# A two-layer vision tower on one core: other lists of steps for four engines, and other warming products

### Which function is being tuned?

```python
h = tok(x, W)                      # 16 images, 36 patches each: 576 tokens x 768 -> 256
h = h + attn0(layernorm(h))        # latent attention, 16 heads of 16, causal, W_DKV, W_UK, W_UV, W_UQ, W_O
h = h + ffn0(layernorm(h))         # int8: rows of lhs and columns of rhs scaled by max|.|/127, rounded, multiplied
h = h + attn1(layernorm(h))        # one k/v head of 64 for 16 query heads, RoPE, causal, Wq, Wkv, Wo
h = h + ffn1(layernorm(h))         # x, gate_w, up_w, down_w and silu(gate)*up are rounded to FP4 in blocks of 16
                                   # with e4m3 scales, then multiplied
def fake_quant_nvfp4(x, global_scale):
    xb = x.reshape(sh[:-1] + (sh[-1] // 16, 16))
    amax = max(|xb|, -1)
    sc8 = clip(amax / 6 * global_scale, 0, 448).astype(float8_e4m3fn)
    dq = sc8 / global_scale
    return sign(xb) * FP4_VALS[digitize(clip(|xb| / dq, 0, 6), FP4_MIDS)] * dq
```

### What was edited?

The four lists are written anew, each with the same steps as before in another order, and `WARM` has other places and counts: 574 products in place of 474. What a step does is unchanged. The order of jobs over the four PSUM banks follows TensorE's list and so changes with it. Among the moves:

- `scores0.3` goes ahead of `pT0.0`, and `st1.0` follows `prob0.3` on VectorE.
- On TensorE `ctx1.0 ctx1.1 out1.0 out1.1` follow one another, after `scores1.2`.
- `gate.1` goes ahead of `scores1.3`, `gate.2` ahead of `out1.3`; on VectorE `hidden.1` goes ahead of `shift1.3`, `hidden.2` ahead of `st3.3`.

```diff
--- before.py
+++ after.py
@@ -129,49 +129,47 @@
 
 
 PE_ORDER = steps("""
-    embed.0 embed.3 embed.4 xn0.0 wmaxT.0 wmaxB.0 xn0.1 xn0.2 xn0.3 ckv.0 xn0.4 q0.0 k0.0 v0.0 scores0.0
-    scores0.1 wmaxT.1 ckv.1 v0.1 pT0.0 wmaxB.1 k0.1 q0.1 v0.2 scores0.2 v0.3 ctx0.0 rhsQ.0 pT0.1 out0.0 pT0.2
-    ctx0.1 ctx0.2 out0.1 out0.2 xn1.0 wT4.0 ffn0.0 scores0.3 xn1.1 xn2.0 ffn0.1 q1.0 xn1.2 xn2.1 qT1.0 k1.0
-    wmaxT.2 pT0.3 ffn0.2 q1.1 ctx0.3 xn2.2 k1.1 out0.3 out0.4 kT1.0 kT1.1 wmaxB.2 qT1.1 q1.2 wT4.1 wT4.2
-    scores1.0 xn1.3 wT4.3 k1.2 ffn0.3 qT1.2 kT1.2 v1.0 v1.1 scores1.1 pT1.0 xn2.3 ctx1.0 xn1.4 q1.3 k1.3 out1.0
-    qT1.3 kT1.3 ffn0.4 pT1.1 scores1.2 xn2.4 ctx1.1 k1.4 out1.1 q1.4 kT1.4 v1.2 v1.3 qT1.4 scores1.3 pT1.2 xn3.0
-    ctx1.2 gate.0 pT1.3 wT4.4 out1.2 wT4.5 ctx1.3 xn3.1 out1.3 out1.4 xn3.2 gate.1 gate.2 xn3.3 xn3.4 hidT.0
-    gate.3 gate.4 hidT.1 hidT.2 down.0 down.1 down.2 hidT.3 hidT.4 down.3 down.4
+    embed.0 embed.3 embed.4 xn0.0 wmaxT.0 xn0.1 xn0.2 wmaxB.0 ckv.0 q0.0 k0.0 v0.0 xn0.3 scores0.0 xn0.4
+    scores0.1 ckv.1 rhsQ.0 q0.1 wmaxT.1 wmaxB.1 k0.1 v0.1 wT4.0 wT4.1 scores0.2 scores0.3 pT0.0 pT0.1 ctx0.0
+    ctx0.1 v0.2 v0.3 out0.0 out0.1 pT0.2 pT0.3 ctx0.2 ctx0.3 out0.2 xn1.0 ffn0.0 out0.3 out0.4 xn1.1 xn2.0
+    ffn0.1 q1.0 xn1.2 xn2.1 k1.0 k1.1 xn1.3 ffn0.2 qT1.0 ffn0.3 q1.1 v1.0 kT1.0 kT1.1 wmaxT.2 xn2.2 xn2.3
+    wmaxB.2 qT1.1 q1.2 k1.2 k1.3 scores1.0 qT1.2 kT1.2 q1.3 scores1.1 xn1.4 qT1.3 kT1.3 v1.1 scores1.2 pT1.0
+    ffn0.4 pT1.1 ctx1.0 ctx1.1 out1.0 out1.1 v1.2 xn2.4 k1.4 kT1.4 pT1.2 wT4.2 wT4.3 q1.4 xn3.0 gate.0 xn3.1
+    qT1.4 ctx1.2 gate.1 scores1.3 out1.2 wT4.4 wT4.5 v1.3 pT1.3 ctx1.3 xn3.2 gate.2 out1.3 out1.4 hidT.0 hidT.1
+    xn3.3 xn3.4 gate.3 gate.4 hidT.2 down.0 down.1 down.2 hidT.3 hidT.4 down.3 down.4
 """)
 
 ACT_ORDER = steps("""
-    embed.0 embed.1 embed.2 nm0.0 nm0.1 embed.3 nm0.2 embed.4 xn0.0 xn0.1 nm0.3 xn0.2 nm0.4 xn0.3 ckv.0 xn0.4
-    q0.0 k0.0 rhsT.0 v0.0 exp0.0 ckv.1 v0.1 pT0.0 k0.1 q0.1 v0.2 exp0.1 v0.3 exp0.2 ctx0.0 rhsQ.0 pT0.1 pT0.2
-    nm1.0 ctx0.1 ctx0.2 ln1.0 xn1.0 wT4.0 nm1.1 nm1.2 ln1.1 nm2.0 xn1.1 xn2.0 exp0.3 ln1.2 xn1.2 nm2.1 xn2.1
-    qT1.0 pT0.3 nm2.2 ctx0.3 xn2.2 kT1.0 kT1.1 nm1.3 qT1.1 nm1.4 wT4.1 ln1.3 wT4.2 xn1.3 wT4.3 exp1.0 qT1.2
-    kT1.2 v1.0 v1.1 nm2.3 ln1.4 pT1.0 xn2.3 ctx1.0 xn1.4 exp1.1 qT1.3 kT1.3 pT1.1 nm2.4 xn2.4 ctx1.1 exp1.2
-    nm3.0 nm3.1 kT1.4 v1.2 qT1.4 v1.3 pT1.2 xn3.0 exp1.3 ctx1.2 gate.0 pT1.3 wT4.4 wT4.5 ctx1.3 xn3.1 nm3.2
-    xn3.2 gate.1 gate.2 nm3.3 nm3.4 xn3.3 xn3.4 hidT.0 gate.3 gate.4 hidT.1 hidT.2 hidT.3 hidT.4
+    embed.0 embed.1 embed.2 nm0.0 embed.3 nm0.1 nm0.2 embed.4 xn0.0 xn0.1 xn0.2 nm0.3 ckv.0 nm0.4 q0.0 k0.0
+    rhsT.0 xn0.3 xn0.4 v0.0 ckv.1 rhsQ.0 exp0.0 q0.1 exp0.1 k0.1 v0.1 wT4.0 wT4.1 pT0.0 pT0.1 exp0.2 ctx0.0
+    ctx0.1 exp0.3 v0.2 v0.3 pT0.2 pT0.3 nm1.0 nm1.1 ctx0.2 ctx0.3 ln1.0 xn1.0 nm1.2 ln1.1 xn1.1 nm2.0 xn2.0
+    nm1.3 nm1.4 ln1.2 ln1.3 xn1.2 nm2.1 xn2.1 xn1.3 qT1.0 nm2.2 v1.0 kT1.0 nm2.3 kT1.1 xn2.2 xn2.3 qT1.1 ln1.4
+    qT1.2 kT1.2 xn1.4 qT1.3 exp1.0 kT1.3 v1.1 exp1.1 pT1.0 pT1.1 ctx1.0 ctx1.1 exp1.2 nm2.4 v1.2 xn2.4 nm3.0
+    nm3.1 kT1.4 pT1.2 wT4.2 wT4.3 xn3.0 gate.0 xn3.1 qT1.4 ctx1.2 gate.1 wT4.4 exp1.3 wT4.5 nm3.2 v1.3 pT1.3
+    ctx1.3 xn3.2 gate.2 nm3.3 nm3.4 hidT.0 hidT.1 xn3.3 xn3.4 gate.3 gate.4 hidT.2 hidT.3 hidT.4
 """)
 
 DVE_ORDER = steps("""
-    st0.0 st0.1 st0.2 wmax.0 st0.3 wmaxT.0 st0.4 wmaxB.0 rhsT.0 wscale.0 wmax.1 wround.0 shift0.0 wmaxT.1
-    prob0.0 wround.1 wmaxB.1 shift0.1 wscale.1 deq.0 shift0.2 prob0.1 prob0.2 st1.0 wmax.2 ln1.0 st1.1 st1.2
-    st2.0 ln1.1 ln1.2 shift0.3 st2.1 q1.0 prob0.3 wmaxT.2 k1.0 wround.2 st2.2 q1.1 k1.1 st1.3 st1.4 wmaxB.2
-    wround.3 ln1.3 q1.2 ln1.4 shift1.0 k1.2 st2.3 prob1.0 wscale.2 deq.1 shift1.1 wround.4 q1.3 prob1.1 k1.3
-    st3.0 st2.4 shift1.2 prob1.2 wround.5 st3.1 k1.4 q1.4 ln3.0 shift1.3 prob1.3 hidden.0 st3.2 fp4.0 ln3.1
-    st3.3 st3.4 hidden.1 hidden.2 ln3.2 fp4.1 fp4.2 hidden.3 hidden.4 fp4.3 fp4.4 down.0 down.1 down.2 down.3
-    down.4
+    st0.0 st0.1 st0.2 wmax.0 st0.3 wmaxT.0 st0.4 wmaxB.0 rhsT.0 wscale.0 wmax.1 wround.0 shift0.0 shift0.1
+    wround.1 wmaxT.1 wmaxB.1 prob0.0 prob0.1 wscale.1 deq.0 shift0.2 shift0.3 prob0.2 prob0.3 st1.0 st1.1 wmax.2
+    wround.2 ln1.0 st1.2 ln1.1 st2.0 st1.3 st1.4 ln1.2 st2.1 ln1.3 q1.0 k1.0 k1.1 st2.2 st2.3 q1.1 wmaxT.2
+    wround.3 wmaxB.2 ln1.4 q1.2 k1.2 k1.3 wscale.2 q1.3 deq.1 shift1.0 shift1.1 prob1.0 prob1.1 st2.4 wround.4
+    shift1.2 wround.5 prob1.2 st3.0 st3.1 k1.4 ln3.0 q1.4 hidden.0 hidden.1 shift1.3 st3.2 prob1.3 ln3.1 fp4.0
+    hidden.2 st3.3 st3.4 fp4.1 ln3.2 fp4.2 hidden.3 hidden.4 fp4.3 fp4.4 down.0 down.1 down.2 down.3 down.4
 """)
 
 POOL_ORDER = steps("""
-    st0.0 st0.1 st0.2 st0.3 st0.4 late0.0 wmul.0 wadd.0 wmul.1 wadd.1 late0.1 st1.0 wmul.2 wmul.3 st1.1 st1.2
-    st2.0 st2.1 q1.0 st2.2 wadd.2 q1.1 st1.3 st1.4 wadd.3 q1.2 st2.3 wmul.4 q1.3 st2.4 wmul.5 st3.0 wadd.4
-    wadd.5 st3.1 q1.4 hidden.0 st3.2 st3.3 fp4.0 st3.4 hidden.1 hidden.2 fp4.1 fp4.2 hidden.3 hidden.4 fp4.3
-    fp4.4
+    st0.0 st0.1 st0.2 st0.3 st0.4 late0.0 wmul.0 wadd.0 wmul.1 wadd.1 late0.1 wmul.2 wmul.3 st1.0 st1.1 wadd.2
+    st1.2 st2.0 st1.3 st1.4 st2.1 q1.0 st2.2 st2.3 q1.1 wadd.3 q1.2 q1.3 wmul.4 wmul.5 wadd.4 wadd.5 st2.4 st3.0
+    st3.1 q1.4 hidden.0 hidden.1 st3.2 fp4.0 hidden.2 st3.3 st3.4 fp4.1 fp4.2 hidden.3 hidden.4 fp4.3 fp4.4
 """)
 
 
 WARM = {
-    ("start", 0): 100, ("xn0", 3): 13, ("scores0", 0): 9, ("pT0", 0): 11, ("k0", 1): 8, ("pT0", 1): 12,
-    ("xn1", 1): 24, ("xn2", 1): 18, ("scores1", 1): 9, ("ctx1", 0): 11, ("out1", 1): 9, ("qT1", 4): 21,
-    ("scores1", 3): 21, ("ctx1", 2): 13, ("out1", 3): 18, ("xn3", 3): 60, ("down", 1): 37, ("hidT", 3): 60,
-    ("hidT", 4): 20,
+    ("start", 0): 100, ("ckv", 0): 11, ("wmaxB", 1): 10, ("xn1", 0): 22, ("ffn0", 0): 8, ("xn2", 0): 28,
+    ("xn2", 1): 18, ("scores1", 2): 16, ("pT1", 1): 8, ("k1", 4): 14, ("kT1", 4): 9, ("xn3", 0): 16,
+    ("gate", 0): 8, ("pT1", 3): 46, ("ctx1", 3): 15, ("gate", 2): 10, ("hidT", 1): 60, ("xn3", 3): 60,
+    ("gate", 3): 8, ("down", 2): 27, ("hidT", 3): 60, ("hidT", 4): 20,
 }
```

### What does the profiler show before the change?

One profiled execution on the slowest core, in us unless ns is written; L12 is line 12 of the kernel. 1 busy time (PEld: TensorE's weight loads), 2 busy tenths in 40 slices (PEclk: granted clock), 3 DMA queues, 4 the chain that ended last, 5 costly groups with the idle time before them and its releaser, 6 DMA issues.

```text
span 192.2 us, 5486 instructions
## 1 busy us (share of the span) xinstructions
PE 160.7 (84%) x2301; PEld 113.6 (59%) x2301; DVE 142.6 (74%) x323; ACT 89.0 (46%) x213; POOL 78.4 (41%) x103
## 2 busy tenths in 40 slices
PE   7979899897986979999999999797999950095943
PEld 7758556565764464758757776673767440043842
DVE  0007897999988589788988639695858599999991
ACT  2114767788656163269760560349550440065021
POOL 2005546430394244993345094600160824044660
PEclk9999999999999799999999999999999997579999
DMA  3899920050000000000000000000000000000003
GB/s 109 312 427 418 416 91 3 15 210 3 0 3 5 0 3 0 0 3 3 3 2 0 3 3 0 3 5 0 0 3 0 0 3 2 0 0 0 3 18 105
DMA packets 3128, 10.47 MB, mean 54 GB/s; under 512 B 608, under 2 KB 1312, under 8 KB 2464
## 3 DMA queue, kind: packets, MB, share of 16 engines
q1 hardware_dynamic: 2816, 10.13, 13.6%
q10 hardware_dynamic: 288, 0.00, 0.1%
HBM read 9.54 MB, written 0.59 MB: 53 GB/s over the span
## 4 chain that ended last, share of the span: by engine, by line
PE 43%; DVE 27%; POOL 9%; DMA 6%; ACT 5%; issue 4%; SPq 3%; DVEq 0%
PE ring L910 13%; PE ring L930 9%; DMA wraw<-in_gate_w 6%; POOL wraw L441 3%; PE ring L1166 3%; PE S L1136 3%; DVE area_b L857 3%; DVE blk_h L676 2%; PE ring L1120 2%; POOL wq L451 2%; PE ring L903 2%; DVE wq L685 2%; PE ring L1171 2%; DVE wq L684 2%; ACT area_c L490 2%
## 5 line engine op out<-in xcount | busy, mean ns | idle before, releaser
L418 POOL TENSOR_SCALAR ve<-mv 128x1 f32<-128x1 f32 x20 | 4.9, 245 | 48.8 <-DVE mv L705 47.8
L919 PE MATMUL ring<-warm_b 128*128 128x72 bf16 x474 | 19.8, 203 | 3.0 <-DVE area_b L857 1.7
L919 PEld LDWEIGHTS ring<-warm_b 128*128 128x128 bf16 x474 | 18.1, 103 | 5.1 <-DVE area_b L857 1.9
L523 ACT ACTIVATE xn<-h,neg_mr,rstd 128x256 f32<-128x256 f32 x20 | 11.9, 601 | 17.3 <-POOL neg_mr L423 17.2
L462 POOL TENSOR_TENSOR area_b<-area_b,blk_h 128x1024 f32<-128x1024 f32 (+1 forms) x5 | 9.1, 1820 | 25.7 <-DVE blk_h L673 25.7
L930 PE MATMUL ring<-w_b_s,xnT 128*128 128x512 f32 (+1 forms) x40 | 18.2, 644 | 0.3 <-issue 0.3
L910 PE MATMUL ring<-w_o_s,area_c 128*128 128x256 f32 (+1 forms) x80 | 18.3, 383 | 0.0
L910 PEld LDWEIGHTS ring<-w_o_s,area_c 128*128 128x128 f32 (+1 forms) x80 | 14.0, 179 | 3.0 <-issue 0.3
L490 ACT ACTIVATE area_d<-ring 100x288 f32<-100x288 f32 (+2 forms) x32 | 11.8, 408 | 7.6 <-PE ring L1171 5.1
L704 DVE BATCH_NORM_STATS2 st<-h 128x6 f32<-128x256 f32 x20 | 8.5, 423 | 8.0 <-ACT h L508 7.2
L451 POOL TENSOR_TENSOR wq<-w_magic,blk_w 128x1024 bf16<-128x1024 bf16 x6 | 11.6, 1929 | 6.8 <-DVE w_magic L686 6.8
(11 more groups left out here) (177 smaller groups left out, 383.9 us busy)
## 6 DMA issues: line engine op xcount, KB each, us to landing
area_a<-in_emb SPq DMA_DIRECT2D x6, 416.0 KB, 7.9
w_b_s<-in_w_b SPq DMA_DIRECT2D x1, 1152.0 KB, 16.2
wraw<-in_gate_w SPq DMA_DIRECT2D x1, 1024.0 KB, 11.4
wraw<-in_up_w SPq DMA_DIRECT2D x1, 1024.0 KB, 13.9
w_o_s<-in_w_o SPq DMA_DIRECT2D x1, 1024.0 KB, 18.5
wraw<-in_down_w SPq DMA_DIRECT2D x1, 1024.0 KB, 5.0
w_a_s<-in_w_a SPq DMA_DIRECT2D x1, 576.0 KB, 9.6
w_o_rhs_s<-in_w_o_rhs SPq DMA_DIRECT2D x1, 512.0 KB, 12.0
```

What stands on the lines that cost most here:

```text
L523: act.activation(xn[:, i, :], h[:, i, :], ACT.Identity, bias=neg_mr[:, i:i + 1], scale=rstd[:, i:i + 1]).then_inc(xn_ready[n], 1)
L919: pe.matmul(ring[begun[0] % RING][:, 0:72], warm_b[:, :], warm_b[:, 0:72], start=True, stop=True)
```

### How long did it take before?

| | |
|---|---|
| median of 3 runs | 193.96 us (192.11 to 194.06) |
| the profiled execution | 194.01 us, span 192.2 us |
| mean granted TensorE clock | 0.962 of full speed |
| busy: PE, PE weight load | 160.7 us (84%), 113.6 us (59%) |
| busy: VectorE, ScalarE, GpSimd | 142.6 us (74%), 89.0 us (46%), 78.4 us (41%) |
| warming products | 474, 19.8 us of PE (within the 160.7) |

### What was expected?

Where the change acts, TensorE was taken as limit from about 70 to 120 us, then VectorE from ln3.0. Filled gaps (2.7) and q1.0's clock (1.6) gave 193.96 - 2.7 - 1.6 = 189.7 us, range 186.0 to 194.5.

### Did it help?

Slower: a run takes 3.5% more time than it did.

The changed kernel takes 200.21 us (median of 4 runs, 198.83 to 201.31), the kernel before 193.74 us beside it. The ratio is 1.035, 95% interval 1.026 to 1.044: 3.5% slower. Executions that took over 1.5% longer than the fastest of their kernel are left out of every ratio here, but not of the medians in us. The profiled execution took 199.66 us with a span of 197.9 us.

What follows compares the result with a forecast made beforehand.

Steps and rivals of the forecast that it cites:

- The step that failed: VectorE's late part: gate and hidden steps of tiles 1 and 2, moved forward, fill gaps; 2.7 us gained after a deduction.
- a new wait: VectorE ahead of hidden.0, which now follows ln3.0 with only q1.4 between: 1.0 us taken off the gain.
- the gaps that were to be filled: VectorE's waits of 2.05 us for out1.2 and 1.65 us for out1.4, together 3.7 us, filled by moved steps.
- The part behind st3.4: VectorE from st3.4 to ln3.2: two hidden steps, 9.3 us on the final path, move ahead of out1.4 and st3.4.
- The clock of q1.0: TensorE: with more warming products and steps close ahead, q1.0's eight products drop from 5.28 towards 3.67 us, saving 1.6 us.
- The warming products: TensorE: 100 more cost 3.5 us, counted as nothing since 46 stand before pT1.3, where TensorE waits for VectorE anyway.
- The other side: st1.0 about 4 us later on VectorE, held banks delaying out1.2 and v1.3: 196 us; slower by over 1%: 0.13.

### Why was the prediction wrong?

It said 189.7 us (186.0 to 194.5), faster; the kernel took 200.21. The main cause of the slow-down is the order of ScalarE's functions in the late part: gate.0 and gate.1 (Silu) now stand ahead of exp1.3 (Exp), and gate.2 (Silu) behind it. That makes three table loads of 1.28 us in the late part where there was one. Two of them stand ahead of attention group 3's probabilities, on the chain that sets the end, and TensorE, kept waiting, falls to half clock behind them. With Exp in place of Silu in gate.0 and gate.1, and nothing else changed, the same lists took 192.84 us, 7.4 us less than the changed kernel, and 0.991 of the kernel before (0.986 to 0.996) where the changed kernel took 1.035. The prediction has no term for ScalarE's tables.

The times below are counted from the start of ln3.0, VectorE's first rounding step for the FP4 layer. st3.4 is the step that adds the last tile's attention output, and ln3.2 the last rounding of the layer's input.

- **The step that failed: moving the gate and hidden steps of tiles 1 and 2 forward "fills gaps" of VectorE.** The prediction moved 9.3 us of VectorE's work ahead, let it fill 3.7 us of gaps and added 1.0 us for a new wait. By that, st3.4 would have come 6.6 us later. It came 15.96 us later (28.00 to 43.96). Without the two extra switches it was 9.93 us later. So 6.0 of the 9.4 us that the prediction missed are the switches and the clock behind them; 3.3 are the order of the steps itself.
- **What those 3.3 us are.** Group 3's steps (shift1.3, exp1.3, prob1.3, pT1.3, ctx1.3, out1.3, out1.4) wait for one another. They took 23.00 us from shift1.3 to st3.4 before, 24.27 after, and 20.87 in the new order without the extra switches. Before, hidden.0 ran in their shadow. Now hidden.0 and hidden.1 stand ahead of shift1.3, which without the extra switches began 12.06 us later than before. Of the gaps that were to be filled, the one of 2.05 us ahead of st3.2 is gone, but the one of 1.65 us ahead of st3.4 is still there, 1.72 us, and VectorE now waits 2.59, 2.35 and 4.62 us ahead of hidden.0, the sum in prob1.3 and hidden.2 (1.31, 0.64 and 2.94 without the extra switches). How the 3.3 us divide further is read from the traces; no run shows it by itself. Even without the extra switches the new order took 1.1 us longer from ln3.0 to the end than the old one (70.32 against 69.26), where 2.7 us less were forecast. Its lead over the kernel before arose ahead of ln3.0, which began at 120.38 and not at 122.94 us.
- **The part behind st3.4 was nearly right.** The two hidden steps left it as forecast. From st3.4 to ln3.2 it takes 3.74 us instead of 10.75. That is 7.0 us of the 9.3 that were counted, since one of the steps that scale and round hidden (fp4.1) now stands there. From ln3.2 to the end it takes 28.81 instead of 30.51, another 1.7.
- **The clock of q1.0.** It was right that q1.0's eight products come back from 5.28 to 3.67 us. The 1.6 us didn't reach the end: q1.0 began 7.4 us later, behind group 3's work of layer 0, and a lower clock stood elsewhere (0.83 from 50 to 60 us). out1.1 ended at nearly the same time, 118.2 against 118.5 us. With the new early lists and the old late ones the kernel took 1.005 of the time before (0.999 to 1.012): no gain at the end. By that run this term of the sum should have been zero. In the changed kernel ln3.0, which there stands ahead of q1.4, does begin 1.55 us sooner than before (121.39 against 122.94); with the old late part behind the new early one it didn't (123.88).
- **The warming products.** The 100 more were priced at 3.5 us of TensorE and then at nothing. They took 6.0 us of it, as some ran at the lower clock (60 of them 3.66 us, where 60 took 2.11), but they aren't the cause. Without 71 of the late ones the kernel took 204.36 us. With 116 instead of 46 ahead of pT1.3 it took 198.13 us, 2.1 us less than with 46. The 46 end 2.55 us ahead of the step that they were to keep warm for; without the extra switches that gap was 1.13 us.
- **The other side.** The prediction's way to a slower time was 196 us by a later st1.0 (the step that adds layer 0's first attention output) and held PSUM banks. st1.0 did begin 5.9 us later (55.77 against 49.84), but nothing of that was left when out1.1 ended, and out1.2 and v1.3 followed the products ahead of them without idle time. Another mechanism acted.

Of table switches: every table load in these traces takes 1.28 us. The Trainium skill, page "ScalarE: Activation LUTs", section "What ACT_TABLE_LOAD costs", puts a load at about 1283 ns, and the traces agree. The same place adds about 1380 ns of drain to a switch. Here the load of exp1.3 starts 0.02 us behind the end of the instruction before it (142.96 + 1.02 to 144.00), and the Exp starts 0.01 us behind the load (144.00 + 1.28 to 145.29). No drain shows in the trace; the measurement decides.

The new order goes from Silu to Exp and back to Silu. The Trainium skill's rule on the same page, "ScalarE: Activation LUTs", section "Table sets: the hidden batching unit", is to do all activations of one set before those of the next; the new order breaks it. The run without the extra switches agrees with the rule (1.035 to 0.991). But two more switches in the kernel before, by one small Exp behind gate.0, cost only 0.3% (-0.2 to +0.9%): the number of switches alone doesn't give the price, their place does.

### What carries over to other kernels?

Where steps change places on ScalarE, write down the sequence of functions before and after and count the table loads; then ask for each load whether the chain to the end passes through it. A gap of an engine inside a chain of dependent steps isn't free room: work that is put ahead of the chain can move the gap instead of filling it. Warming products have to end close ahead of the step that they serve, so a count set for one length of wait can be too small once the wait grows: here 46 products were enough with 1.13 us left behind them, and not with 2.55.

### What did the runs show of the hardware?

Two table loads of 1.28 us that stood on the chain cost 6.2 us from ln3.0 to the end (7.4 us by the medians). They are 2.56 us of that themselves, and about 3 us are TensorE's products, and what follows them, at the lower clock behind the longer waits. Behind 2.55 us idle ahead of pT1.3 (46 warming products had run before it) the granted clock was 0.98 for 2.4 us more and then 0.50 from 150.5 to 157.0 us, and ctx1.3 took 2.20 us instead of 1.20. With 1.13 us idle there (no extra switches) and with 0.27 us (116 products) it stayed at 1.00. The onset wasn't the same each time: with the same instructions up to there, the low stretch around gate.1 lasted from about 133.6 to 137.1 us in the changed kernel (clock 0.55), and in the one without the 71 products it was 0.51 from 131 to 140 us. Two more loads in the old order, by one small Exp behind gate.0, where most of their time was hidden, cost 0.6 us of 194.
